# The second normalisation: VectorE splits its residual, TensorE centres in one-pass products

### What is the reference?

```python
x = _layernorm(x + _L0_gnn_ref(x, adj, ...))
x = _layernorm(x + _L1_gnn_ref(x, adj, ...))   # GCN twice, then four LSTM passes over windows; this norm
x = _layernorm(x + _L2_gnn_ref(x, W, adj))     # attention
x = _layernorm(x + _L3_gnn_ref(x, ...))

def _layernorm(x, axis=-1, eps=1e-05):
    m = jnp.mean(x, axis=axis, keepdims=True)
    v = jnp.var(x, axis=axis, keepdims=True)
    return (x - m) / jnp.sqrt(v + eps)
```

### What was edited?

ScalarE copies only tiles 0 and 1 of `X`, at items 60 and 61 of the LSTM's list. For tiles 2 to 15 VectorE, after the LSTM, reads `X` in the order of `hl` and writes a high part (a copy rounded to float32r) and a low part (the difference) into a new tensor `x2` of four slots; TensorE centres these tiles by four float32r products in place of one float32 and two float32r products. VectorE splits tile t ahead of its multiplication of tile t - 3, and TensorE takes the mean of the squares two tiles after the centring instead of one. `x2` lies over tensors of the LSTM, so the first split waits for the LSTM's last gate products.

```diff
+            x2, = stage(("x2", [P, 8, 512], F32R))
...
+        MOVED = 2
         def moved(t):
-            return X[:, cols(t + 2, W)] if t + 2 < T else ring[:, 14 + t % 2, :]
+            return ring[:, 14 + t, :]
+        def x_parts(t):
+            return [x2[:, 2 * (t % 4) + q, :] for q in range(2)]
-        MOVE_AT = 40
+        MOVE_AT = 60
...   (VectorE)
+            def split2(t):
+                if t == MOVED:
+                    dve.wait_ge(s["gates_ready"], n_gate)
+                if t >= MOVED + 4:
+                    dve.wait_ge(s["cen2"], t - 3)
+                hi, lo = (x.rearrange("f (n b) -> f n b", b=GRP) for x in x_parts(t))
+                x = quad(X, t).rearrange("f b n -> f n b")
+                dve.tensor_copy(hi, x).then_inc(s["x2_h"], 1)
+                dve.wait_ge(s["x2_h"], t + 1 - MOVED)
+                dve.tensor_tensor(lo, x, hi.bitcast(F32), ALU.subtract).then_inc(s["x2_l"], 1)
...
-            for t in range(T):
-                dve.wait_ge(s["rs2"], t + 1)
-                dve.tensor_tensor(quad(X, t), by_batch(bank[t % 4][:, :]), by_batch(sq_r(t % 4)), ALU.mult).then_inc(s["ln2"], 1)
+            for t in range(MOVED, T + 3):
+                if t < T:
+                    split2(t)
+                if t >= 3:
+                    v = t - 3
+                    dve.wait_ge(s["rs2"], v + 1)
+                    dve.tensor_tensor(quad(X, v), by_batch(bank[v % 4][:, :]), by_batch(sq_r(v % 4)), ALU.mult)\
+                        .then_inc(s["ln2"], 1)
...   (ScalarE, in the LSTM)
-                if 0 <= n < T:
-                    t = 2 * (T // 2 - 1 - n // 2) + n % 2
+                if 0 <= n < MOVED:
...
-                    elif n % 2 == 0:
-                        act.wait_ge(s["moved"], n)
-                    act.activation(moved(t).rearrange("f (n b) -> f n b", b=GRP),
-                                   quad(X, t).rearrange("f b n -> f n b"), ACT.Copy).then_inc(s["moved"], 1)
+                    act.activation(moved(n).rearrange("f (n b) -> f n b", b=GRP),
+                                   quad(X, n).rearrange("f b n -> f n b"), ACT.Copy).then_inc(s["moved"], 1)
...   (TensorE)
-            for t in range(T + 1):
+            for t in range(T + 2):
                 if t < T:
-                    if t == 0:
-                        pe.wait_ge(s["moved"], T)
+                    if t < MOVED:
+                        pe.wait_ge(s["moved"], t + 1)
+                    else:
+                        pe.wait_ge(s["x2_l"], t + 1 - MOVED)
...
-                    mm(bank[t % 4][:, :], cent[:, :].bitcast(F32), moved(t), True, False)
-                    for x in (hl_hi, hl_lo):
-                        ins = mm(bank[t % 4][:, :], cent[:, :], x[:, cols(t, W)], False, x is hl_lo)
+                    if t < MOVED:
+                        mm(bank[t % 4][:, :], cent[:, :].bitcast(F32), moved(t), True, False)
+                    else:
+                        hi, lo = x_parts(t)
+                        mm(bank[t % 4][:, :], cent[:, :], hi, True, False)
+                        mm(bank[t % 4][:, :], cent[:, :], lo, False, False)
+                    mm(bank[t % 4][:, :], cent[:, :], hl_hi[:, cols(t, W)], False, False)
+                    ins = mm(bank[t % 4][:, :], cent[:, :], hl_lo[:, cols(t, W)], False, True)
                     ins.then_inc(s["cen2"], 1)
-                if t >= 1:
-                    v = t - 1
+                if t >= 2:
+                    v = t - 2
                     pe.wait_ge(s["sq2"], v + 1)
```

More of the change, by code:

```diff
@@ L195, in build_program @@
                   "z1_copied", "z1_low", "gates_ready", "gates_read", "prod", "c_done", "tc_ready", "h_new",
-                  "h_high", "h_done", "moved"]
+                  "h_high", "h_done", "moved", "x2_h", "x2_l"]
         names += ["xs_a", "q_pe", "k_pe", "v_pe", "q_hi", "k_hi", "q_lo", "k_lo", "v_c", "stk00", "stk01", "stk10", "stk11", "s_done",
@@ L783, in _ @@
             dve.wait_ge(s["h_done"], n_item)
-            for t in range(T):
-                dve.wait_ge(s["rs2"], t + 1)
-                dve.tensor_tensor(quad(X, t), by_batch(bank[t % 4][:, :]), by_batch(sq_r(t % 4)), ALU.mult)                   .then_inc(s["ln2"], 1)
+            for t in range(MOVED, T + 3):
[6 more added lines that the diff above has]
+                        .then_inc(s["ln2"], 1)
             def attend(t, u, k):
```

### Where does the old version spend its time?

One profiled execution on the slowest core, in us unless ns is written; L12 is line 12 of the kernel. 1 busy time (PEld: TensorE's weight loads), 2 busy tenths in 40 slices (PEclk: granted clock), 3 DMA queues, 4 the chain that ended last, 5 costly groups with the idle time before them and its releaser, 6 DMA issues.

```text
span 869.4 us, 16868 instructions
## 1 busy us (share of the span) xinstructions
PE 808.9 (93%) x4912; PEld 631.5 (73%) x4912; DVE 654.1 (75%) x1632; ACT 659.0 (76%) x1489; POOL 182.5 (21%) x250
## 2 busy tenths in 40 slices
PE   7998998988899999999999978999999998999995
PEld 7983336988778889898777436666666674598995
DVE  4878795777699988778666447888888886666784
ACT  2656595555798876999556868999999997858687
POOL 5630001110000202000000025445544530206400
PEclk8999998999999999999999999999999999999999
DMA  5360001000000000000000017556555630000023
GB/s 146 91 230 0 1 0 49 1 0 1 26 0 1 25 1 1 1 1 1 0 1 1 0 37 175 115 117 142 132 115 115 144 74 1 0 2 2 19 80 97
DMA packets 37797, 42.26 MB, mean 49 GB/s; under 512 B 5360, under 2 KB 23920, under 8 KB 37232
## 3 DMA queue, kind: packets, MB, share of 16 engines
q1 hardware_dynamic: 36320, 41.17, 18.9%
q10 hardware_dynamic: 1296, 0.42, 0.2%
q0 software_dynamic: 128, 0.00, 0.0%
HBM read 12.21 MB, written 4.19 MB: 19 GB/s over the span
## 4 chain that ended last, share of the span: by engine, by line
PE 56%; ACT 17%; DVE 15%; issue 10%; ACTq 1%; DVEq 1%; POOL 1%; DMA 0%; SPq 0%; POOLq 0%
PE bank L1205 53%; ACT ring L1102 7%; DVE ring L735 2%; ACT hl_hi L1016 2%; DVE ring L800 1%; PE bank L1472 1%; ACT y_hi L1036 1%; ACT spl L1135 1%; DVE pts L818 1%; ACT att_out L1118 1%; PE bank L1611 1%; ACT ring L1059 1%; ACT ring L997 1%; DVE hl_lo L780 1%; DVE ring L770 1%
## 5 line engine op out<-in xcount | busy, mean ns | idle before, releaser
L1059 ACT ACTIVATE ring<-bank,bl 128x512 f32<-128x512 f32 (+1 forms) x252 | 154.0, 666 | 42.5 <-PE bank L1205 41.6
L1102 ACT ACTIVATE ring<-ring,den 128x256 f32<-128x256 f32 x256 | 127.6, 503 | 15.1 <-DVE den L800 14.9
L800 DVE CUSTOM_DVE_ANT_0 ring<-bank,mbias 128x256 f32<-128x256 f32 x256 | 96.3, 419 | 27.5 <-PE bank L1205 27.4
L1205 PE MATMUL bank<-hl_hi,w_hi 128*128 128x512 f32 (+1 forms) x252 | 93.8, 372 | 2.0 <-ACT ring L1059 1.5
L1205 PE MATMUL bank<-hl_lo,w_hi 128*128 128x512 f32 (+1 forms) x252 | 93.4, 371 | 0.0
L1205 PE MATMUL bank<-hl_hi,w_lo 128*128 128x512 f32 (+1 forms) x252 | 93.2, 370 | 0.0
L523 POOL CAST stk<-spl 32x1024 fp32r<-32x1024 f32 x64 | 66.3, 1035 | 84.2 <-DVE spl L836 74.7
L1472 PE MATMUL bank<-ident,ring 128*128 128x128 f32 x512 | 78.2, 276 | 4.6 <-DVE pts L818 1.8
L1205 PE MATMUL bank<-stk 128*128 128x256 f32 x256 | 72.4, 366 | 7.3 <-DVE den L800 6.7
L1205 PEld LDWEIGHTS bank<-stk 128*128 128x128 f32 x256 | 41.0, 192 | 36.4 <-DVE den L800 21.8
L1472 PEld LDWEIGHTS bank<-ident,ring 128*128 128x128 f32 x512 | 57.7, 141 | 11.5 <-DVE pts L818 7.3
(11 more groups left out here) (245 smaller groups left out, 2213.3 us busy)
## 6 DMA issues: line engine op xcount, KB each, us to landing
stk<-spl SPq DMA_DIRECT2D x192, 128.0 KB, 2.4
ring<-in_x_tok SPq DMA_DIRECT2D x32, 128.0 KB, 2.4
X<-in_x_feat SPq DMA_DIRECT2D x4, 1024.0 KB, 8.2
out_x<-ring SPq DMA_DIRECT2D x32, 128.0 KB, 1.8
ring<-in_wih_t SPq DMA_DIRECT2D x4, 256.0 KB, 2.7
ring<-in_whh_t SPq DMA_DIRECT2D x4, 256.0 KB, 3.0
adjs<-in_adj SPq DMA_DIRECT2D x1, 256.0 KB, 2.8
adjt<-in_adj_t SPq DMA_DIRECT2D x1, 256.0 KB, 3.3
```

Of the source, the lines that this page charges most:

```text
L800: ins = dve.tensor_tensor_reduce(pr(j0)[:, h * N:(h + 1) * N], bank[3 + j0 % 2][:, h * N:(h + 1) * N], mbias[:, r, h, :], -1.0, -NEG, ALU. ...
L1059: act.activation(ring[:, 2 * gate + u, 0:width], bank[2 * gate + u][:, 0:width], ACT.Tanh if gate == 2 else ACT.Sigmoid, bias=bl[:, p - 1, ...
L1102: ins = act.activation(pr(j0)[:, h * N:(h + 1) * N], pr(j0)[:, h * N:(h + 1) * N], ACT.Exp, scale=-1.0, bias=den[:, j0, h:h + 1], accum_ou ...
L1205: return pe.matmul(o, l, r, start=first, stop=last)
```

### What were the times without the change?

| | |
|---|---|
| median of 3 runs | 873.02 us (870.81 to 873.75) |
| the profiled execution | 871.24 us, span 869.4 us |
| PE busy | 808.9 us, 93% |
| ACT busy | 659.0 us, 76% |
| DVE busy | 654.1 us, 75% |
| LSTM | from about 230 us to 479 us of the span |
| second normalisation | from about 474 us to 515 us |
| granted TensorE clock, 474 to 515 us | 1.00 |

### What was expected?

VectorE was to bound the second normalisation at 3.2 us per tile: plus 13.5 us there, minus 2 us in the LSTM, summed as plus 11 us to 884 us, range 875 to 890 us; slower by over 0.3% had 0.87.

### Faster or slower?

Change in run time: +1.6%.

The changed kernel takes 886.16 us (median of 5 runs, 884.52 to 886.64) against 873.02 us (5 runs, 870.81 to 875.37): a ratio of 1.0155, 95% interval 1.0136 to 1.0174.

What follows compares the result with a forecast made beforehand.

Steps and rivals of the forecast that it cites:

- TensorE's saving: Second normalisation: float32 product about 0.85 us against 0.23 us for float32r, so about 0.4 us less of TensorE per tile.
- 13.5 us were forecast: Second normalisation: ends near 528 us instead of 514.7 us, so attention starts 13.5 us later.
- The cost of a split: VectorE in the normalisation: strided copy and subtraction at 1.07 us each, 2.14 us per split.
- 3.2 us per tile: Second normalisation: VectorE's need per tile with splits added, setting the pace where a tile had taken 2.18 us.
- the prediction's own sum: VectorE's work in the normalisation: 14 x 2.14 + 16 x 1.07 = 47 us, plus about 2 us of waits.
- 2 us of waits at the ends: Normalisation: about 2 us of waits at the start and the end of the chain, added to VectorE's 47 us.
- The strongest other side of the prediction: Normalisation: strided reading costs VectorE nothing, split 1.1 us, pace 2.2 us; kernel 870 us with copies gone from the LSTM.
- Minus 2 us: LSTM: 14 ScalarE copies of 1.19 us leave; TensorE waited 1.5 us there, perhaps a little more hidden, so 2 us back.

### Why was the prediction right in its sum and where a step missed?

**Main cause.** The kernel became 13 us slower because VectorE took over work that ScalarE had done beside the LSTM, and does it inside the normalisation, ahead of each tile. Two things made that dear: the splits read `X` with a step of 1 KiB, and the mean of the squares, taken two tiles after the centring, left a ring of waits that holds only two tiles. The place was forecast, the ring was not. TensorE's saving there, one float32 product turned into two one-pass products, is worth nothing while it waits 18.1 us for the low parts. The normalisation grew from 35.8 to 52.1 us, 16.3 us, where 13.5 us were forecast. With the mean put back to one tile behind and the splits reading contiguous columns (those of other tokens, so for the time only), it took 35.4 us: those two things are the loss.

**The cost of a split was mis-sized.** The prediction took 1.07 us for the copy and as much for the subtraction, since both read with a step of a graph. It called that about twice the usual, which fits ScalarE's copy; VectorE's 1.07 and 1.09 us are 1.6 times its contiguous 0.69 us. The subtraction took 1.05 us, the copy 0.69 us. So VectorE's own pace is not 3.2 us per tile but 2.7 us: with the mean taken one tile behind the centring, its chain had no wait and a tile took 2.69 us. The Trainium skill, "Vector Engine (DVE) Microarchitecture Reference", section "Measured stream behaviour on trn2", gives 1.73 ns per column where one source hops 4 KiB at every element and 1.054 ns where all are contiguous; the hop here is 1 KiB. An estimate by that page is 512 x 0.68 ns = 0.35 us more for the subtraction; the runs have 1.048 against 0.692 us, 0.36 us more, and agree.

**The pace of 3.14 us had another cause than the one named, and the closeness of the forecast is luck.** With the copy at its measured 0.69 us, the prediction's own sum is 14 x 0.38 = 5.3 us shorter, about 879 us. The measured pace came out near the forecast 3.2 us because a ring of waits filled the gap. The prediction looked at each engine's work and put 2 us of waits at the ends; it did not follow the new lag of TensorE. The change takes the mean of the squares two tiles after the centring, so the mean of tile t - 2 stands behind the centring of tile t, which waits for the split of t; the next split but one waits for the multiplication of t - 2. That ring is 6.29 us long and holds two tiles. With the mean one tile behind it holds three, which by an estimate from the same 6.29 us is 2.1 us per tile, below VectorE's own 2.69 us. That kernel took 877.3 us, 1.0062 times the kernel before, where the change as it stands took 886.2 us, 1.0155 times. The same lag delays the first multiplication: it came 7.5 us after the LSTM's last low part, 4.2 us with the mean one behind, 3.1 us in the kernel before. About 1.5 us of the 7.5 us are not the lag's: in that trace TensorE's granted clock was at its lower level there, and its six products took 3.54 us where they take 2.07 us later. VectorE waited 10.4 us in all, not 2 us.

**Reading with a step was the other half.** Contiguous reading alone brought the kernel to 881.2 us, as the ring stayed. With the mean one tile behind as well, it took another 7.1 us off the stage (42.5 to 35.4 us), and the kernel took 868.9 us, a little under the 872.0 us of the kernel before. The strongest other side of the prediction, 870 us if a split cost only 1.1 us, would therefore have come true only with the means in the old order as well.

**The LSTM gave back what was forecast.** Minus 2 us were forecast, 2.1 us are in the traces, from 247.7 to 245.6 us. The kernel before without the 14 copies has the same 245.6 us, and the difference opens where the copies had been; its whole time, 870.9 against 872.0 us, is too close to show that by itself.

**What is not explained.** After the normalisation the profiled run was 1.3 us longer than before, and the forecast had nothing for it. Most of that recurs: from one VectorE instruction of attention to the same later one (570.2 to 701.1 us of the kernel before), all four kernels that split on VectorE need 131.8 us, and both that don't need 130.9 us. So 0.9 us go with the change; no run shows why. The rest of the stretch differs among the six traces without such an order, and may be the chance of single executions.

### What carries over to other kernels?

When work moves between engines, price it on the new engine by the same access pattern, and ask what it stood beside in the old place: copies that cost an LSTM 2 us came back as 1.7 us per tile on the engine that had to be ready first. A lag that is added to give slack also moves a product behind a newer wait: follow the ring from one engine's output back to its next input, and divide its length by the tiles that it holds, as well as adding up each engine's work. If an engine that should be the bottleneck still waits at every tile, as VectorE did here for 0.60 and 0.18 us in turn, something else sets the pace; here it was such a ring.

### What did the runs show of the hardware?

- A step of a graph (256 float32 elements) between the elements read did not slow VectorE's instructions alike: the subtraction went from 0.69 to 1.05 us, the copy from 0.42 to 0.69 us. In the same order ScalarE's copies took 1.15 to 1.19 us in the median, its contiguous ones from SBUF 0.63 us.
- After TensorE had waited 3.9 us for the first low part, its granted clock was lower for some microseconds. Windows of the changed kernel:

```profile
476.00:480.00 4.00, 1.34 (x3) 1.15 (x4) 3.86 (x6) 1.02 (x2) 0.00 (x0) 0.80 0.00 0
480.00:482.40 2.40, 2.40 (x6) 1.34 (x6) 0.31 (x1) 0.17 (x1) 0.00 (x0) 0.63 0.00 0
482.40:484.00 1.60, 1.57 (x6) 0.61 (x4) 0.39 (x1) 1.57 (x3) 0.00 (x0) 1.00 0.00 0
```

The third number from the end of a row is the granted clock: 0.80, 0.63, then 1.00 again; the mean over a stretch lies between the two levels, 1.2 and 2.4 GHz. At the lower level one-pass products of 512 columns started 0.43 us apart (479.25, 479.68, 480.11 by their weight loads) and 0.23 us apart afterwards. The two shares amount to about 3.4 us at the lower level. It cost about 1.5 us ahead of the first multiplication, as the chain of waits shows, first in the changed kernel, then in the one with contiguous reads alone, which has the same order of products and no dip:

```profile
478.66 3.54 PE bank L1225 x6
```

```profile
478.79 2.07 PE bank L1225 x6
```

The kernel with both edits showed such a dip too (0.78 and 0.66 in the same two stretches), after waits of 1.9 and 0.3 us; the kernels with one edit each, and the kernel before, did not, though the one with contiguous reads alone had waited 3.3 us. So these runs don't show what makes the clock fall. The dip explains none of the pace in the middle, where the clock was 1.00.
